# L0 cross-attention as one stream of 64 steps: bias products once per tile, weights scaled on ScalarE

## The chip, the cores and the metric

The kernel runs on one core of one Trainium2 chip. The metric is the time of one execution on the device in microseconds (us). The core has the engines TensorE (PE in the profile, its weight loads PEld), VectorE (DVE), ScalarE (ACT), GpSimd (POOL) and SyncE (SP, which here only issues transfers).

## The reference

The program is a small network of two layers over latents `x` (16 x 64 x 256) and a context `ctx_1024` (16 x 1024 x 256): cross-attention, self-attention, feed-forward, and the same three again. The change touches only the first, L0 cross-attention; the rest is left out here.

```python
def _layernorm(x, eps=1e-05):
    ...
    return (x - m) / jnp.sqrt(v + eps)

def _L0_xattn_ref(inputs_q, inputs_kv, Wq, bq, Wk, bk, Wv, bv, Wo, bo):
    H, HD = (16, 64)
    q = jnp.einsum('bsd,dhe->bshe', inputs_q, Wq) + bq
    k = jnp.einsum('bsd,dhe->bshe', inputs_kv, Wk) + bk
    v = jnp.einsum('bsd,dhe->bshe', inputs_kv, Wv) + bv
    q = q / jnp.sqrt(jnp.asarray(HD, dtype=q.dtype))
    scores = jnp.einsum('bqhd,bkhd->bhqk', q, k)
    weights = jax.nn.softmax(scores, axis=-1)
    ctx = jnp.einsum('bhqk,bkhd->bqhd', weights, v)
    return jnp.einsum('bqhd,hde->bqe', ctx, Wo) + bo

x = x + _L0_xattn_ref(_layernorm(x), ctx_1024, ...)
```

## The kernel before

The stage keeps the 1024 latents as T = 8 tiles of 128 rows (two batch elements each) and the 16 heads as 8 pairs. Keys and values are never formed: a query head is multiplied with Wk^T first ("projection", 64 to 256 columns) and then with the context itself, and the weighted average is taken over the context rows and multiplied with Wv afterwards. One step `n` covers two pairs of heads of one batch element, so a tile has STEPS1 = 8 steps and the stage has 64. The two pairs of a step are `pr` 0 and 1; each has 128 query rows against 1024 context rows.

Scores and averages run with operands split into a high and a low part of a rounded type, three passes per product (`PASSES`). The split costs work on all engines: GpSimd splits each context (`split_context`, L680), ScalarE copies the high part of projection and probabilities out of PSUM, VectorE subtracts to get the low part.

A step on TensorE consists of `scores(n, 0)` and `scores(n, 1)` (L450, 12 passes each), the `project` of the next step (L425), `average` of the step before (L475, 48 passes), two times eight transposes of the probabilities (`transposed`, L460), `values` (L485) and `query_dot_bias` (L434). The last one is the product of queries and the key bias; it shifts all scores of a row by the same amount, and the kernel takes it into the exponent's bias `nb` as the reference's arithmetic has it. VectorE finds the row maximum (`peak`, L558), makes `nb` from it in two small operations (L560, L562), takes the reciprocal of the row sum (L567), scales the weights (`weights`, L569), subtracts for the low parts (L576, L548), copies the average `u` (L581) and adds the value bias (L589). ScalarE does the exponentials (L651) and the high parts (L644, L660).

All engines work through lists written out by hand, in order, with counted semaphores. Per tile there is a loop over its eight steps, with the next step's projection already started. At the tile's end the list changes: `normed_transposed` (L402) and `queries` (L413) of the next tile, the last transposes, the next projection, then `average` and `values` of the last step alone, and the output product (L521) with the addition to `x` on VectorE (L635, L637). Only then come the next tile's scores.

Four 2-KB banks of PSUM hold the scores of the two pairs; two banks `TP` take the transposes; bank `QP` takes projection, bias products and the transposed tile, and bank `U` takes averages, values and the output product. GpSimd splits the context of batch b + 2 when the averages over batch b are through, and SyncE loads the next context when a split is done. VectorE also takes statistics of the context for a later stage (L528).

## Time and profile before

| | us |
|---|---|
| median of 3 runs (2926.53 to 2933.43) | 2931.31 |
| the profiled execution | 2928.21 |
| its span, from first to last instruction | 2926.9 |
| first score product of the stage, from the span's start | 46.53 |
| last addition to `x` of the stage begins | 1204.9 |

The profiled execution lies 3.1 us below the median. The stage that the change touches takes the first 41% of the span. In the profile a row of the time line gives start and length in us, the engine, the source line, the operation with its tiles and shapes, and in brackets the idle time of the engine before it with what ended it.
### The profile page before, as it was taken

To read this page: it belongs to the slowest core of one execution; us is meant where nothing else is said; L and a number is where in the kernel's file an instruction comes from. 1 tells how busy PE (TensorE), PEld (TensorE's weight loads), DVE (VectorE), ACT (ScalarE), POOL (GpSimd) and SP (SyncE) were. 2 spreads that over 40 slices of the span, in tenths; PEclk is the share of its full clock that TensorE was granted. 3 is DMA by queue.
4 is the path that set the end of the run, shared out by engine and by line. 5 is a ranking of instruction groups with operands and counts; after the bars stand their busy time and mean duration, and the time that the engine had idled before them with its cause. 6 is when DMAs were issued, how large, how long until landed. Compare 5 with 4: busy or idle time off the path is not lost.

```text
span 2926.9 us, 33976 instructions
## 1 busy us (share of the span) xinstructions
PE 2551.0 (87%) x13960; PEld 2032.0 (69%) x13960; DVE 1571.8 (54%) x3128; ACT 653.8 (22%) x1213; POOL 447.4 (15%) x209
## 2 busy tenths in 40 slices
PE   4989898989898989687649899998989989788779
PEld 3979797979797979565526565665656556677648
DVE  3766665757665656545465445454454554433431
ACT  1323232323232323222112111121111211222200
POOL 3222222222222221001012111121111210000000
PEclk9999999999999999877779999999999999889889
DMA  5000000000000000300000000000000000100103
GB/s 167 30 30 30 29 30 29 30 29 30 30 30 29 30 29 1 115 0 1 6 24 29 15 15 15 15 29 15 15 15 15 15 15 1 58 1 1 54 19 123
DMA packets 64649, 87.34 MB, mean 30 GB/s; under 512 B 5552, under 2 KB 55664, under 8 KB 64496
## 3 DMA queue, kind: packets, MB, share of 16 engines
q1 hardware_dynamic: 58112, 82.40, 8.4%
q10 hardware_dynamic: 6384, 2.77, 0.4%
q8 instruction: 111, 1.82, 0.3%
q14 instruction: 42, 0.34, 0.0%
HBM read 84.12 MB, written 1.05 MB: 29 GB/s over the span
## 4 chain that ended last, share of the span: by engine, by line
PE 68%; DVE 17%; issue 7%; POOL 5%; ACT 2%; ACTq 1%; DVEq 0%; POOLq 0%
PE bank L475 13%; PE bank L450 10%; PE bank L990 8%; PE bank L959 4%; PE bank L460 3%; POOL ctx_buf L1277 3%; POOL raw L1268 2%; PE bank L943 2%; PE bank L485 2%; PE bank L425 2%; DVE kcs L1115 2%; PE bank L1343 2%; PE bank L753 1%; PE bank L1023 1%; PE bank L1302 1%
## 5 line engine op out<-in xcount | busy, mean ns | idle before, releaser
L475 PE MATMUL bank<-probT_high,ctx_high 128*128 128x256 f32 x1024 | 303.0, 296 | 4.8 <-DVE probT_low L576 4.8
L475 PE MATMUL bank<-probT_low,ctx_high 128*128 128x256 f32 x1024 | 295.7, 289 | 0.0
L475 PE MATMUL bank<-probT_high,ctx_low 128*128 128x256 f32 x1024 | 295.6, 289 | 0.0
L959 PE MATMUL bank<-kcs,q_bd 128*128 128x512 f32 x512 | 235.0, 601 | 18.6 <-DVE probT L1142 11.7
L990 PE MATMUL bank<-probT,ctx_buf 128*128 128x256 f32 x1024 | 233.2, 381 | 14.5 <-DVE probT L1143 10.7
L943 PE MATMUL bank<-ctxT_buf,w_k 128*128 128x512 f32 x512 | 233.0, 598 | 0.0
L990 PEld LDWEIGHTS bank<-probT,ctx_buf 128*128 128x128 f32 x1024 | 190.8, 190 | 50.8 <-DVE probT L1143 12.6
L651 ACT ACTIVATE prob<-bank,nb 128x1024 f32<-128x1024 f32 x128 | 143.0, 1117 | 369.5 <-DVE nb L562 369.5
L660 ACT ACTIVATE probT_high<-bank 128x512 fp32r<-128x512 f32 x256 | 139.0, 595 | 380.2 <-PE bank L460 380.2
L450 PE MATMUL bank<-ctxT_high,qp_high 128*128 128x512 f32 x512 | 212.1, 414 | 0.0
L1268 POOL TENSOR_TENSOR raw<-raw,gb 128x1024 f32<-128x1024 f32 x32 | 75.2, 2349 | 880.2 <-DVE raw L1101 880.2
L475 PEld LDWEIGHTS bank<-probT_high,ctx_high 128*128 128x128 f32 x1024 | 203.2, 198 | 7.3 <-DVE probT_low L576 6.4
L475 PEld LDWEIGHTS bank<-probT_low,ctx_high 128*128 128x128 f32 x1024 | 202.8, 198 | 0.0
L475 PEld LDWEIGHTS bank<-probT_high,ctx_low 128*128 128x128 f32 x1024 | 202.7, 198 | 0.0
L450 PE MATMUL bank<-ctxT_high,qp_low 128*128 128x512 f32 x512 | 201.5, 394 | 0.0
L450 PE MATMUL bank<-ctxT_low,qp_high 128*128 128x512 f32 x512 | 201.0, 393 | 0.0
L1115 DVE TENSOR_TENSOR kcs<-bank,rope 128x512 f32<-128x512 f32 x256 | 164.3, 683 | 67.3 <-PE bank L943 67.3
L558 DVE TENSOR_REDUCE mx<-bank 128x1 f32<-128x1024 f32 x128 | 156.0, 1219 | 81.3 <-PE bank L450 80.9
L576 DVE TENSOR_TENSOR probT_low<-bank,probT_high 128x512 fp32r<-128x512 f32 x256 | 164.4, 683 | 29.3 <-ACT probT_high L660 29.1
L959 PEld LDWEIGHTS bank<-kcs,q_bd 128*128 128x128 f32 x512 | 92.0, 189 | 123.4 <-issue 99.5
L943 PEld LDWEIGHTS bank<-ctxT_buf,w_k 128*128 128x128 f32 x512 | 93.8, 191 | 93.1 <-issue 92.1
L460 PE MATMUL bank<-ident,prob 128*128 128x128 f32 x1024 | 134.1, 274 | 27.6 <-DVE probT_low L576 23.6
(278 smaller groups left out, 4350.4 us busy)
## 6 DMA issues: line engine op xcount, KB each, us to landing
ctxT_buf<-in_ctx_T SPq DMA_DIRECT2D x16, 1024.0 KB, 4.9
ctx_buf<-in_ctx SPq DMA_DIRECT2D x16, 1024.0 KB, 7.5
raw<-in_ctx SPq DMA_DIRECT2D x16, 1024.0 KB, 5.2
big<-in_L_ffn_W SPq DMA_DIRECT2D x8, 1024.0 KB, 7.6
ctxT_buf<-in_L_ffn_W SPq DMA_DIRECT2D x4, 1024.0 KB, 5.1
ctx_buf<-in_L_ffn_W SPq DMA_DIRECT2D x4, 1024.0 KB, 8.0
x<-in_x SPq DMA_DIRECT2D x1, 1024.0 KB, 5.8
big<-in_L_xattn_Wq SPq DMA_DIRECT2D x1, 1024.0 KB, 7.6
```

The source lines that it names most:

```text
L450: m = pe.matmul(banks[pr][:, cols], qp1[n % 2][a][:, k, pr * P:(pr + 1) * P], ctxT_hl[b][c][:, k, cols], start=k == 0 and a + c == 0, stop ...
L460: m = pe.transpose(TP[c // 4][:, (c % 4) * P:(c % 4 + 1) * P], prob1[pr][:, c * P:(c + 1) * P], ident[:, :])
L475: m = pe.matmul(U[:, k * 2 * P:(k + 1) * 2 * P], ctx_hl[b][a][:, c, k * P:(k + 1) * P], probT1[p][:, c, :], start=c == 0 and a + p == 0, s ...
L558: dve.tensor_reduce(mx1[pr][:, :], banks[pr][:, :], AX.X, ALU.max).then_inc(vec.up(), 1)
L576: dve.tensor_tensor(probT1[1][at], TP[hf].rearrange("p (c q) -> p c q", c=4), probT1[0][at], ALU.subtract).then_inc(pT1_lo.up(), 1)
L651: act.activation(prob1[pr][:, :], banks[pr][:, :], ACT.Exp, bias=nb1[pr][:, 0:1], scale=SCALE1, accum_out=rs1[pr][:, 0:1]).then_inc(ex1_se ...
L660: act.activation(probT1[0][at], TP[hf].rearrange("p (c q) -> p c q", c=4), ACT.Copy).then_inc(pT1_hi.up(), 1)
L943: m = pe.matmul(KPS[:, cols], w_k4[:, k, m_ * P:(m_ + 1) * P], ctxT_buf[b % 2][:, k, cols], start=k == 0, stop=k == KD - 1)
L959: pe.matmul(SPS[:, cols], q_bd4[:, part, m_, b, :], kcs4[:, part, cols], start=part == 0, stop=part == 1)
L990: m = pe.matmul(U[:, k * 2 * P:(k + 1) * 2 * P], src, probT4[s % 2][:, c, :], start=c == 0, stop=c == KC)
L1115: dve.tensor_tensor(kcs4[:, part, cols], KPS[:, cols], rope4[:, part, cols], ALU.mult).then_inc(kcs4_set.up(), 1)
L1268: pool.tensor_tensor(raw4[:, c, :], raw4[:, c, :], gb4[:, 0:1, :].broadcast_to([P, KC // 2, D]), ALU.mult).then_inc(gam4.up(), 1)
```

## The change

**One stream.** The loop over tiles is gone; one loop runs over 64 steps, and `average` and `values` of step n - 1 always lie in step n, across tile ends too. The tile's own work is spread over the steps j = 0 to 7 of a tile: the output product of the tile before at j = 1, normalising the next tile at j = 2, its transposes at j = 3, its queries in four parts at j = 4 to 7. All of these now use bank `QP`. `average` and `transposed` are cut in halves that alternate, all transposes go through one bank, and the scores of pair 1 are cut in halves around the last transposes.

**Bias products once per tile.** At the start VectorE multiplies Wq with the key bias and sums per head (`bias_weights`), which needs one more broadcast load, `bk_row1`, and a product of the two biases on TensorE. Per tile one product of `xT1` with these weights gives the bias terms of all heads (`query_dot_bias(t)`).

**Scaling.** The factor 1/8 is applied when the projection is copied out of PSUM; `nb` is one operation instead of two; the reduction returns the negative maximum. The weights are scaled by ScalarE, which also copies the average `u`; VectorE keeps the reciprocal.

```diff
@@ tiles @@
-        qbk1 = [sb(f"qbk1_{n}", [P, 2], tmp) for n in range(2)]
+        qbk1 = [sb(f"qbk1_{n}", [P, BT, M1], tmp) for n in range(2)]
...
-    QP, U, TP = bank(6), bank(7), (bank(4), bank(5))
+        wq_bk1, bk_row1 = [p[:, :] for p in prob1], attn1[:, :, :].rearrange("p m q -> p (m q)")
+    QP, U, TP = bank(6), bank(7), bank(4)
+    TP4 = (bank(4), bank(5))
@@ xattn0_tensor @@
-        def queries(t):
+        def queries(t, s):
             pe.wait_ge(xT1_set.sem, t + 1)
             if t > 0:
-                pe.wait_ge(ex1_set.sem, 2 * STEPS1 * t - 1)
...
+                pe.wait_ge(qp1_lo.sem, STEPS1 * (t - 1) + 6 + s)
+            elif s > 0:
+                pe.wait_ge(q1_set.sem, 2 * s)
+            if s == G1 - 1:
+                query_dot_bias(t)
...
+        def query_dot_bias(t):
+            pe.wait_ge(wb1_set.sem, 1)
+            for k in range(KD):
+                m = pe.matmul(QP[:, 2 * P:2 * P + 2 * M1], xT1[:, k, :], wb1[:, k, :], start=k == 0, stop=k == KD - 1)
+            m.then_inc(qb1_ps.up(), 1)
...
-        for t in range(T):
-            first, last = t * STEPS1, t * STEPS1 + STEPS1 - 1
-            scores(first, 0)
-            for n in range(first, last + 1):
...
+        for n in range(LAST1 + 1):
+            t, j = n // STEPS1, n % STEPS1
+            if n < LAST1:
+                project(n + 1)
+            if n > 0:
+                average(n - 1, 0)
+            transposed(n, 0, 0)
+            if n > 0:
+                average(n - 1, 1)
+            transposed(n, 0, 1)
+            if j == 1 and t > 0:
+                output(t - 1)
+            if j == 3 and t + 1 < T:
+                normed_transposed(t + 1)
+            if j >= 4 and t + 1 < T:
+                queries(t + 1, j - 4)
+            if n < LAST1:
+                scores(n + 1, 0, 0)
+                scores(n + 1, 0, 1)
+            transposed(n, 1, 0)
+            if n > 0:
+                values(n - 1)
+            if n < LAST1:
+                scores(n + 1, 1, 0)
+            transposed(n, 1, 1)
+            if n < LAST1:
+                scores(n + 1, 1, 1)
+        average(LAST1, 0)
+        average(LAST1, 1)
+        values(LAST1)
+        output(T - 1)
@@ xattn0_vector @@
+        def bias_weights():
+            dve.wait_ge(d_w1, 16 * N_W1)
+            dve.tensor_tensor(bb1[:, :], bq1[:, :], bk1[:, :], ALU.mult).then_inc(bb1_in.up(), 1)
+            for k in range(KD):
+                dve.tensor_tensor(wq_bk1[k], Wq1[:, k, :], bk_row1, ALU.mult).then_inc(vec.up(), 1)
+            dve.wait_ge(vec.sem, vec.n)
+            for k in range(KD):
+                m = dve.tensor_reduce(wb1[:, k, :], wq_bk1[k].rearrange("p (h e) -> p h e", e=S), AX.X, ALU.add)
+            m.then_inc(wb1_set.up(), 1)
...
-            dve.tensor_reduce(mx1[pr][:, :], banks[pr][:, :], AX.X, ALU.max).then_inc(vec.up(), 1)
+            dve.tensor_reduce(mx1[pr][:, :], banks[pr][:, :], AX.X, ALU.max, negate=True).then_inc(vec.up(), 1)
             dve.wait_ge(vec.sem, vec.n)
-            dve.tensor_scalar(nb1[pr][:, :], mx1[pr][:, :], qbk, -SCALE1, ALU.add, ALU.mult).then_inc(vec.up(), 1)
-            dve.wait_ge(vec.sem, vec.n)
-            dve.scalar_tensor_tensor(nb1[pr][:, :], qbk, SCALE1, nb1[pr][:, :], ALU.mult, ALU.add).then_inc(
+            dve.tensor_scalar(nb1[pr][:, :], mx1[pr][:, :], qbk, qbk, ALU.subtract, ALU.add).then_inc(
                 nb1_set.up(), 1)
...
-            dve.reciprocal(ri1[pr][:, :], rs1[pr][:, :]).then_inc(vec.up(), 1)
-            dve.wait_ge(vec.sem, vec.n)
-            dve.tensor_scalar(prob1[pr][:, :], prob1[pr][:, :], ri1[pr][:, 0:1], None, ALU.mult).then_inc(
-                pr1_set.up(), 1)
+            dve.reciprocal(ri1[pr][:, :], rs1[pr][:, :]).then_inc(ri1_set.up(), 1)
@@ xattn0_scalar @@
+        def weights(n, pr):
+            act.wait_ge(ri1_set.sem, 2 * n + pr + 1)
+            act.activation(prob1[pr][:, :], prob1[pr][:, :], ACT.Copy, scale=ri1[pr][:, 0:1]).then_inc(
+                pr1_set.up(), 1)
...
+        def average(n):
+            act.wait_ge(av1_ps.sem, 2 * n + 2)
+            if n > 0:
+                act.wait_ge(va1_ps.sem, n)
+            act.activation(u1[:, :, :], halves(U), ACT.Copy).then_inc(u1_set.up(), 1)
@@ scalar_program @@
         act.dma_start(bo1[:, :], everywhere("L0_xattn_bo")).then_inc(d_w1, 16)
+        act.dma_start(bk_row1, everywhere("L0_xattn_bk_row")).then_inc(d_w1, 16)
```

How the lists move, at three places. On TensorE, before, at the end of the first tile (L475 average, L413 queries, L460 transposes, L485 values, L425 projection, L434 bias products; the last rows are the average of the tile's last step):

```order
L475 MATMUL bank<-probT_high,ctx_1_low 128x256
L413 MATMUL bank<-xT,big 128x128 x16
L460 MATMUL bank<-ident,prob_0 128x128 x8
L485 MATMUL bank<-u,big 128x128 x4
L460 MATMUL bank<-ident,prob_1 128x128 x8
L425 MATMUL bank<-q_bd,big 128x128 x4
L434 MATMUL bank<-bk,q_bd 128x1 x2
L475 MATMUL bank<-probT_high,ctx_1_high 128x256
```

and now, at the seventh step of the same tile (L492 average, L479 transposes, L427 queries, L468 scores):

```order
L492 MATMUL bank<-probT_high,ctx_1_low 128x256
L479 MATMUL bank<-ident,prob_0 128x128 x4
L427 MATMUL bank<-xT,big 128x128 x4
L468 MATMUL bank<-ctxT_1_high,qp_1_high 128x512
L468 MATMUL bank<-ctxT_1_low,qp_1_high 128x512
```

Where seven short groups stood one behind the other, a quarter of the queries stands between the transposes and the scores of the next step.

On VectorE, before, from the second peak of a step to the first peak of the next (L558 peak, L560 and L562 `nb`, L567 and L569 weights, L581 `u`, L576 low part of the probabilities, L528 statistics, L589 values, L553 bias copy):

```order
L558 TENSOR_REDUCE mx_1<-bank 128x1 [waits sc1_ps]
L560 TENSOR_SCALAR nb_1<-mx_1,qbk_0 128x1 [waits vec]
L562 SCALAR_TENSOR_TENSOR nb_1<-qbk_0,nb_1 128x1 [waits vec]
L567 RECIPROCAL ri_1<-rs_1 128x1 [waits ex1_set]
L569 TENSOR_SCALAR prob_1<-prob_1,ri_1 128x1024 [waits vec]
L581 COPY u<-bank 128x512 [waits av1_ps]
L576 TENSOR_TENSOR probT_low<-bank,probT_high 128x4x128 [waits pT1_hi] x2
```

and now (L619 peak, L621 `nb`, L610 low part of the projection, L626 reciprocal, L631 low part of the probabilities, L562 statistics):

```order
L619 TENSOR_REDUCE mx_1<-bank 128x1 [waits sc1_ps]
L621 TENSOR_SCALAR nb_1<-mx_1,qbk_0 128x1 [waits vec]
L610 SCALAR_TENSOR_TENSOR qp_0_low<-bank,qp_0_high 128x512 [waits qp1_hi]
L626 RECIPROCAL ri_1<-rs_1 128x1 [waits ex1_set]
L631 TENSOR_TENSOR probT_low<-bank,probT_high 128x4x128 [waits pT1_hi]
L562 BN_STATS stats_c<-ctx_buf 128x6 [waits d_ctx]
L562 BN_STATS stats_c<-ctx_buf 128x6 x3
L631 TENSOR_TENSOR probT_low<-bank,probT_high 128x4x128 [waits pT1_hi]
L619 TENSOR_REDUCE mx_0<-bank 128x1 [waits sc1_ps]
L621 TENSOR_SCALAR nb_0<-mx_0,qbk_0 128x1 [waits vec]
L631 TENSOR_TENSOR probT_low<-bank,probT_high 128x4x128 [waits pT1_hi]
```

The scaling, the copy of `u` and the second operation of `nb` are gone; the third subtraction of a step still stands behind the next step's first peak.

On ScalarE, before, one step (L644 high part of the projection, L651 exponentials, L660 high part of the probabilities):

```order
L644 ACTIVATE qp_0_high<-bank 128x512 [waits sc1_ps,qp1_ps]
L651 ACTIVATE prob_1,rs_1<-bank,nb_1 128x1024 [waits pT1_ps,nb1_set]
L660 ACTIVATE probT_high<-bank 128x4x128 [waits pT1_ps,av1_ps]
L660 ACTIVATE probT_high<-bank 128x4x128 [waits pT1_ps] x3
L651 ACTIVATE prob_0,rs_0<-bank,nb_0 128x1024 [waits pT1_ps,nb1_set]
```

and now (L701 projection, L708 exponentials, L721 high part of the probabilities, L713 scaling, L727 `u`):

```order
L701 ACTIVATE qp_0_high<-bank 128x512 [waits sc1_ps,qp1_ps]
L708 ACTIVATE prob_1,rs_1<-bank,nb_1 128x1024 [waits pT1_ps,nb1_set]
L721 ACTIVATE probT_high<-bank 128x4x128 [waits pT1_ps,av1_ps]
L713 ACTIVATE prob_1<-prob_1,ri_1 128x1024 [waits ri1_set]
L721 ACTIVATE probT_high<-bank 128x4x128 [waits pT1_ps,av1_ps]
L727 ACTIVATE u<-bank 128x512 [waits av1_ps]
L721 ACTIVATE probT_high<-bank 128x4x128 [waits pT1_ps]
L708 ACTIVATE prob_0,rs_0<-bank,nb_0 128x1024 [waits pT1_ps,nb1_set]
L721 ACTIVATE probT_high<-bank 128x4x128 [waits pT1_ps]
L713 ACTIVATE prob_0<-prob_0,ri_0 128x1024 [waits ri1_set]
```

Two scalings and the copy of `u` have come in between the copies of a step.

## Rows read from the trace of the kernel before

**Rows 1.** The page, busy time of each engine, its share of the span, instructions.

```profile
PE 2551.0 (87%) x13960; PEld 2032.0 (69%) x13960; DVE 1571.8 (54%) x3128; ACT 653.8 (22%) x1213; POOL 447.4 (15%) x209
```

**Rows 2.** Stretches, second tile: length, busy PE, PEld, DVE, ACT, POOL, PEclk, DMA, GB/s.

```profile
197.00:341.00 144.00, 133.11 (x916) 121.52 (x916) 94.31 (x177) 41.13 (x72) 34.91 (x17) 0.99 0.09 30
```

**Rows 3.** Waits of PE from 46 to 1206: total us, times, longest; first and last.

```profile
PE bank L402 <- DVE xs L385: 30.5, 7, 4.4
...
PE bank L460 <- DVE prob L569: 4.0, 8, 1.5
```

**Rows 4.** Time line, weight loads of one step: start, length, engine, line, operation, idle before.

```profile
270.89 1.02 PEld L460 LDWEIGHTS bank<-ident,prob 128*128 128x128 f32 x8
271.88 0.19 PEld L450 LDWEIGHTS bank<-ctxT_high,qp_high 128*128 128x128 f32 x1
...
274.51 1.09 PEld L425 LDWEIGHTS bank<-q_bd,big 128*128 128x128 f32 x8
276.27 0.19 PEld L475 LDWEIGHTS bank<-probT_high,ctx_high 128*128 128x128 f32 x1 [0.67 <-DVE probT_low L576]
...
281.93 0.90 PEld L460 LDWEIGHTS bank<-ident,prob 128*128 128x128 f32 x8
282.98 0.97 PEld L485 LDWEIGHTS bank<-u,big 128*128 128x128 f32 x8
283.87 0.53 PEld L434 LDWEIGHTS bank<-bk,q_bd 128*128 128x128 f32 x4
284.32 0.19 PEld L450 LDWEIGHTS bank<-ctxT_high,qp_high 128*128 128x128 f32 x1
```

**Rows 5.** A boundary: one stretch of it, then queries and output in the time line.

```profile
308.00:312.00 4.00, 1.39 (x7) 1.39 (x8) 3.22 (x4) 0.00 (x0) 2.41 (x1) 0.76 0.21 16
...
317.85 3.73 PE L413 MATMUL bank<-xT,big 128*128 128x128 f32 x32
...
193.03 3.72 PE L521 MATMUL bank<-big,attn 128*128 128x256 f32 x16 [0.70 <-DVE attn L589]
```

**Rows 6.** Groups by line, whole span: count, busy us, mean ns, idle before.

```profile
L651 ACT ACTIVATE prob<-bank,nb 128x1024 f32<-128x1024 f32 x128 | 143.0, 1117 | 369.5 <-DVE nb L562 369.5
L660 ACT ACTIVATE probT_high<-bank 128x512 fp32r<-128x512 f32 x256 | 139.0, 595 | 380.2 <-PE bank L460 380.2
L842 ACT ACTIVATE sm<-sm 128x1024 f32<-128x1024 f32 x16 | 16.9, 1057 | 60.3 <-DVE sm L799 60.3
L576 DVE TENSOR_TENSOR probT_low<-bank,probT_high 128x512 fp32r<-128x512 f32 x256 | 164.4, 683 | 29.3 <-ACT probT_high L660 29.1
L558 DVE TENSOR_REDUCE mx<-bank 128x1 f32<-128x1024 f32 x128 | 156.0, 1219 | 81.3 <-PE bank L450 80.9
L569 DVE TENSOR_SCALAR prob<-prob,ri 128x1024 f32<-128x1024 f32 x128 | 99.6, 778 | 4.5
```

**Rows 7.** Time line of GpSimd and VectorE while a context is split.

```profile
241.25 2.39 POOL L693 TENSOR_TENSOR ctx_low<-ctx_buf,ctx_high 128x1024 fp32r<-128x1024 f32 x1
...
241.76 0.21 DVE L560 TENSOR_SCALAR nb<-mx,qbk 128x1 f32<-128x1 f32 x1
242.01 1.65 DVE L562 SCALAR_TENSOR_TENSOR nb<-qbk,nb 128x1 f32<-128x1 f32 x1
```

**Rows 8.** Time line of the start.

```profile
2.38 1.08 ACTq L1659 DMA_DIRECT2D bo<-in_L_xattn_bo  x1
...
36.10 5.90 PE L413 MATMUL bank<-xT,big 128*128 128x128 f32 x32 [0.52 <-DVE xT L534]
43.50 1.16 PE L425 MATMUL bank<-q_bd,big 128*128 128x128 f32 x8 [1.50 <-DVE q_bd L543]
...
46.53 0.48 PE L450 MATMUL bank<-ctxT_high,qp_high 128*128 128x512 f32 x1
```

**Rows 9.** One line, the addition to `x`: ns min/median/max, first and last start.

```profile
L637 DVE TENSOR_TENSOR x<-x,y x8: 424/2226/2231, 197.2 to 1204.9; 128x256 f32<-128x256 f32 x8
```

**Rows 10.** Stretch of a later stage, columns as in rows 2.

```profile
2540.00:2583.00 43.00, 38.20 (x208) 34.50 (x208) 14.49 (x32) 9.54 (x13) 0.00 (x0) 0.77 0.00 0
```

More of the change, by code:

```diff
@@ L428, in project, with scores @@
             m.then_inc(qp1_ps.up(), 1)
[L430 to L438 removed]
+        def scores(n, pr, half):
             b = n % STEPS1 // G1
[L440 removed]
+            if half == 0:
@@ new lines, in xattn0_tensor @@
+        for half in range(2):
+            scores(0, 0, half)
+        for half in range(2):
+            scores(0, 1, half)
+        for n in range(LAST1 + 1):
[18 more added lines that the diff above has]
+            transposed(n, 1, 0)
+            if n > 0:
+                values(n - 1)
[4 more added lines that the diff above has]
+                scores(n + 1, 1, 1)
@@ new lines, in xattn0_vector @@
+        peak(0, 0)
+        weights(0, 0)
+        for n in range(LAST1 + 1):
+            t, j, batch, s = n // STEPS1, n % STEPS1, n // G1, n % G1
+            peak(n, 1)
+            if n < LAST1:
+                project(n + 1)
+            weights(n, 1)
+            transposed(n, 0, 0)
+            if s == 1 and batch + 1 < B:
+                context_stats(batch + 1, range(KC // 2))
+            if s == 2 and batch + 1 < B:
+                context_stats(batch + 1, range(KC // 2, KC))
+            transposed(n, 0, 1)
+            if j == 1 and t > 0:
+                output(t - 1)
+            if j == 2 and t + 1 < T:
+                normed_tile(t + 1)
+            if j == 3 and t + 1 < T:
+                normed_transposed(t + 1)
+            if j >= 4 and t + 1 < T:
+                queries(t + 1, j - 4)
+            if j == 7 and t + 1 < T:
+                query_dot_bias(t + 1)
+            if n < LAST1:
+                peak(n + 1, 0)
+            transposed(n, 1, 0)
+            if n > 0:
+                values(n - 1)
+            if n < LAST1:
+                weights(n + 1, 0)
+            transposed(n, 1, 1)
@@ L639, in xattn0_scalar @@
+        values(LAST1)
+        output(T - 1)
     def xattn0_scalar():
@@ L663, in xattn0_scalar @@
         deviations()
         project(0)
[L665 to L677 removed]
+        exponentials(0, 0)
@@ new lines, in xattn0_scalar @@
+        weights(0, 0)
+        for n in range(LAST1 + 1):
+            if n < LAST1:
+                project(n + 1)
+            exponentials(n, 1)
+            transposed(n, 0, 0)
+            weights(n, 1)
+            transposed(n, 0, 1)
+            if n > 0:
+                average(n - 1)
+            transposed(n, 1, 0)
+            if n < LAST1:
+                exponentials(n + 1, 0)
+            transposed(n, 1, 1)
+            if n < LAST1:
+                weights(n + 1, 0)
+        average(LAST1)
```

304 lines of the change are left out of this document (131 added, 173 removed).

## The prediction, made before the change was run

> **What bounds the kernel now.** I read the page first: TensorE is busy 87% of the span [rows 1], far ahead of VectorE (54%) and ScalarE (22%). Then the stretches by tile of the first attention stage: of the 144 us of the second tile TensorE is busy 133.11 and VectorE 94.31, so in this stage TensorE sets the pace and what can be won is its idle time, its half-speed time and work that need not be there [rows 2]. The view of waits says what the idle time hangs on: seven lines, the first and last of which are shown, sum to 86 us; the first is the wait for the normalised tile (30.5 us) and no line counts more than 16 waits, one or two per tile [rows 3]. With 64 steps in the stage, TensorE's waits sit at tile boundaries, not in the steps between.
>
> The time line of one step inside a tile, taken at the weight loads, gives the pieces [rows 4]: 8 transposes 270.89 to 271.88 = 0.99; 12 score passes to 274.51 = 2.63; the projection, eight passes, at most 1.09; the 48 passes of the average 276.27 to 281.93 = 5.66; transposes again; values 282.98 to 283.87 = 0.89; the two bias products to 284.32 = 0.45. A step is thus 2 x 2.63 + 2 x 0.99 + 1.05 + 5.66 + 0.89 + 0.45 = 15.29 us of packed TensorE work (the projection is taken at 1.05, near the 1.09 that its loads span; its lower bound is 0.89, which values take with as many passes of the same shape). The same rows show one stall of 0.67: the second half of the peak had waited for GpSimd, see below.
>
> At a boundary three things are added: queries (32 passes, 3.73 us when packed), output (16 passes, 3.72), and waiting. From 308 to 312 TensorE is busy 1.39 of 4 us and its granted clock falls to 0.76 of the mean, which means part of the time at 1.2 GHz instead of 2.4; the dip follows the wait for the normalised tile [rows 5].
>
> **The change on TensorE.** The bias products leave the step: 15.29 - 0.45 = 14.84 us, written out in the new order: projection 1.05, half an average 2.83, 4 transposes 0.50, the other half 2.83, 4 transposes 0.50, scores 2.63, 4 transposes 0.50, values 0.89, half the scores 1.31, 4 transposes 0.50, the rest 1.31 (14.85 with rounding). 64 steps are 950. Per tile come output (8 x 3.72 = 30) and, for seven tiles, queries 3.73, two transposes, estimated 0.3 from 8 in 0.99, and one bias product of the kind that cost 0.45 before: 7 x 4.5 = 31. Packed sum: 950 + 30 + 31 = 1011 us.
>
> Whether it stays packed depends on one round per step. I walk it from the start of the projection: transposes begin at 3.88, 7.21, 10.34 and 13.04; scores end at 10.34, about 0.2 later the last pass has landed. VectorE then does the peak, 1.22 [rows 6], and `nb`, 0.21 [rows 7], and only behind these, in its order, the subtraction (0.68) that frees the one transpose bank: 10.54 + 1.22 + 0.25 + 0.68 + 0.1 of hand-over = 12.8, against 13.04 when TensorE wants the bank. It fits by 0.2 us: the narrowest place. The other three rounds (copy 0.60 on ScalarE, subtraction 0.68, two hand-overs) have 2.8 us or more against some 2. ScalarE per step: 2 x (1.12 + 0.19) for exponentials, 5 copies of 0.60 (projection, four transposes), one for `u`, two scalings: 2.6 + 3.6 + 2.1 = 8.3 of 14.85, and in the walk no scaling ends later than 3 us before its transposes. VectorE: two peaks, four subtractions and the projection's, 2 x 1.22 + 5 x 0.68 = 5.8, plus some 2.5 for statistics and small ones. Neither becomes the bound.
>
> **Scaling on ScalarE.** `prob` x `ri` leaves VectorE (0.78 mean) for ScalarE, where the nearest row, 128x1024 from SBUF to SBUF, takes 1.06 [rows 6]. It costs 0.28 us more per piece, 128 pieces, 36 us; below it could be nothing more than the VectorE value, above 1.12 as the exponential. I cost it at nothing, because ScalarE is idle 6.5 us per step; without that cover it would be the 36. The Trainium skill, ScalarE: Activation LUTs, Rules for kernel authors, says the opposite of this edit: multiplications belong on VectorE. Taken as a rule for the path it would give 36 us back; the rows agree about the single piece, and the walk keeps it off the path.
>
> **Stalls that stay.** First step: nothing to average covers the round of peak, exponential, scaling and split; walked as above it leaves TensorE waiting about 4 us, and half-speed scores as before add 2: 6 (4 to 10). Last step: transposes, `u`, `attn`, output and residual follow one another with a hand-over each: 7 (5 to 9). Normalising the next tile falls into GpSimd's splitting; `xs` can wait for one GpSimd operation of 2.39 [rows 7] and push the peak: 0 to 1.5 per tile, I take 0.5: 3 (0 to 10). The same accounting applied to the old stage, 64 x 15.29 + 60 + 86 of waits, leaves 34 of its 1159 us for half speed and unseen hand-overs; most of it goes with the boundaries, I keep 4 (0 to 12). Stage: 1011 + 6 + 7 + 3 + 4 = 1031.
>
> **The start gets longer.** Scores began at 46.53 after queries at 36.10 and projection at 43.50 [rows 8]. Now ScalarE's queue issues one more broadcast (its neighbour took 1.08) before the Sqrt that everything waits for: +1.1. VectorE inserts the bias weights ahead of the first queries: two products of 128x1024 and two reductions, 4 x 1.22 by the peak's row, and three small ones 0.6: +5.5. The products read two SBUF tiles while GpSimd splits the context, so each may wait up to 2.39: 0 to 4.8, I take 3. Queries go through one bank in four parts with a hand-over each: 4 x (0.93 + 0.3 + 0.9) = 8.5 plus 1.4 for the bias copies, against 7.40: +2.5. One bias product less: -0.45. Sum +11.7 (8.6 to 13.5): scores start at 58.2. The 0.5 MB broadcast also delays the context load by at most 2 us, which the inserted work hides. On SP and GpSimd nothing changes place: the splits wait for the same average under a doubled count, and the loads for the same splits.
>
> **Sum.** The stage ended at 1204.9 + 0.4 = 1205.3 [rows 9]; now 58.2 + 1031 = 1089. That is 116 us less. Everything behind it is untouched. The profiled execution took 2928.2 us, 3 below the median of 2931.3: 2928.2 - 116 = 2812. Against the median 0.2% is 6 us, about what a measurement of this kernel can tell from no change. Bounds: 4 + 5 + 0 + 0 of stalls and 8.6 at the start give 2798, and 0.16 less per projection takes another 10: 2788. On the other side 10 + 9 + 10 + 12 and 13.5 give 2835, and 0.2 us missing at the narrow place in each step adds 13: 2848.
>
> **Rivals.**
> 1. `nb` is locked out by GpSimd. Before, its second operation, which reads two SBUF tiles, waited 1.65 us inside a GpSimd split, while the first, a `tensor_scalar` of the new form's kind, ran in 0.21 in the middle of the same split [rows 7]. The new `nb` is one `tensor_scalar`, so I cost the lock at nothing. Against it: two pointer operands instead of one. If it waits, the split of every second step covers its place, and each such step loses about 1.6 at the narrow place: 32 x 1.6 = 51, time 2863. The Trainium skill, SBUF — State Buffer, Who interferes with whom, lets `tensor_scalar` enter a mode that blocks against GpSimd for a whole instruction; by that sentence alone this rival would hold, and the row at 241.76 disagrees for one element.
> 2. The boundary does not go, it spreads: output, transposes and queries share the projection's bank, and each of six hand-offs per tile costs TensorE a copy and two hand-overs, 1.3. 6 x 7 x 1.3 = 55: 2867. For it: one bank for four uses. Against it: each has most of a step before its next user.
> 3. Slower: the granted clock. With TensorE packed for 1030 us its 2.4 GHz would have to hold; late in the kernel, at 38.20 busy of 43 us, it was granted 0.77 in the mean [rows 10]. If the stream ran at 0.85, between that and full speed, the packed 1011 would become 1189, +178: 2990. It turns into a loss once the stream's mean falls under 1011 / (1011 + 116) = 0.90. Against it: the low stretches have gaps that the stream removes; the second tile's dip followed a wait.
>
> **Chances.** Forecast 0.80, rival 1 0.07, rival 2 0.07, rival 3 0.04, something better or other 0.02. The range 2788 to 2850 holds the forecast's bounds; the rivals, 0.18, lie outside. Faster 0.96, same 0.01, slower 0.03: rival 3 counts as slower in three of four.
>
> **What would show it.** Right: steps of 14.8 to 15.0 between score groups across tile ends, no dip of the granted clock after the first steps, scores first at 55 to 61, PE waits of the stage under 30 us in all, ScalarE's scaling near 1.06. Wrong: TensorE waiting at the fourth transposes behind `probT_low` in most steps (the narrow place), `nb` of 1 to 2 us (rival 1), waits on `q_bd`, `xT` or `y` (rival 2), a mean clock under 0.9 in the stage (rival 3).

## The result, and the profile after

The changed kernel took 2800.31 us in the median (2797.26 to 2801.25) against 2930.43 for the kernel before: 130 us less, ratio 0.9555 with a 95% interval of 0.9538 to 0.9571. A second set of runs later gave 2801.21 (2799.51 to 2802.31), ratio 0.9561 (0.9548 to 0.9574). The forecast was 2812, range 2788 to 2850.

The page, and the tile that answers to [rows 2] (length, busy PE, PEld, DVE, ACT, POOL, PEclk, DMA, GB/s):

```profile
PE 2487.5 (89%) x13738; PEld 1982.8 (71%) x13738; DVE 1375.2 (49%) x2823; ACT 835.7 (30%) x1405; POOL 444.7 (16%) x212
185.50:329.50 144.00, 144.00 (x1010) 132.89 (x1009) 77.32 (x157) 74.33 (x112) 41.51 (x20) 1.00 0.09 30
```

TensorE has no idle time left in 144 us that hold a tile end, where it had 11 us in [rows 2]; ScalarE took over what VectorE gave up. The waits of TensorE from 40 to 1100 us (total us, times, longest; one of 14.4 us, the first of the next stage, is left out):

```profile
PE bank L479 <- DVE probT_low L631: 4.9, 4, 2.2
PE bank L427 <- DVE xT L586: 4.1, 1, 4.1
PE bank L452 <- DVE qbk L605: 3.6, 1, 3.6
PE bank L492 <- DVE probT_low L631: 1.4, 1, 1.4
```

These and a handful of waits of 2.1 us and less make 20 us, all ahead of the stage's steps, in the first two or in the last. Only 8 of the 20 come behind the start of the first scores, where the count of 86 in [rows 3] begins. One step, at the weight loads, answers to [rows 4]:

```profile
314.38 1.09 PEld L452 LDWEIGHTS bank<-q_bd,big 128*128 128x128 f32 x8
315.39 0.19 PEld L492 LDWEIGHTS bank<-probT_high,ctx_high 128*128 128x128 f32 x1
...
324.62 0.59 PEld L479 LDWEIGHTS bank<-ident,prob 128*128 128x128 f32 x4
325.17 0.97 PEld L503 LDWEIGHTS bank<-u,big 128*128 128x128 f32 x8
...
327.33 0.59 PEld L479 LDWEIGHTS bank<-ident,prob 128*128 128x128 f32 x4
...
329.16 0.98 PEld L452 LDWEIGHTS bank<-q_bd,big 128*128 128x128 f32 x7
```

From projection to projection it is 14.78 us, with no row that waits. In the same step VectorE makes `nb` and the subtraction behind it while GpSimd starts on a split (compare [rows 7]):

```profile
326.26 1.89 POOL L762 TENSOR_TENSOR ctxT_high<-ctxT_buf,ones 128x1024 fp32r<-128x1024 f32 x1
326.31 0.27 DVE L621 TENSOR_SCALAR nb<-mx,qbk 128x1 f32<-128x1 f32 x1
326.50 0.68 DVE L631 TENSOR_TENSOR probT_low<-bank,probT_high 128x512 fp32r<-128x512 f32 x1
```

The fourth transposes start at 327.33, 0.15 after that subtraction ends: the narrow place. Single lines (ns min/median/max), for [rows 6, 7, 9]:

```profile
L621 DVE TENSOR_SCALAR nb<-mx,qbk x128: 272/273/276, 67.6 to 1052.6; 128x1 f32<-128x1 f32 x128
L713 ACT ACTIVATE prob<-prob,ri x128: 1142/1142/1153, 69.4 to 1055.4; 128x1024 f32<-128x1024 f32 x128
L648 DVE TENSOR_TENSOR x<-x,y x8: 424/425/426, 215.1 to 1076.6; 128x256 f32<-128x256 f32 x8
```

So the stage ends at 1076.6 + 0.4 = 1077.0; it ended at 1205.3 [rows 9]. Its start, for [rows 8]:

```profile
31.96 0.20 DVE L383 RECIPROCAL rstd<-sd 128x8 f32<-128x8 f32 x1 [21.99 <-ACT sd L389]
...
42.32 2.07 PE L427 MATMUL bank<-xT,big 128*128 128x128 f32 x8 [4.07 <-DVE xT L586]
...
56.19 1.78 DVE L605 SCALAR_TENSOR_TENSOR qbk<-qb_in,bb_b 128x16 f32<-128x16 f32 x1
...
61.57 0.79 PE L468 MATMUL bank<-ctxT_high,qp_high 128*128 128x512 f32 x1 [1.41 <-DVE qp_low L610]
```

The scores begin 15.0 us later than before. Between first scores and last addition lie 1015.5 us, before 1158.8: the stage gave 143 and its start took back 15.

### The profile page after: what moved, and what is told of

It is laid out like the page before. It is cut to its first block, busy times and chain, and to the rows that moved or that the text cites. A ratio compares the mean times of both kernels' runs of the same rounds, so it can differ in the third digit from the quotient of the medians.

```text
span 2798.2 us, 33859 instructions
## 1 busy us (share of the span) xinstructions
PE 2487.5 (89%) x13738; PEld 1982.8 (71%) x13738; DVE 1375.2 (49%) x2823; ACT 835.7 (30%) x1405; POOL 444.7 (16%) x212
## 4 chain that ended last, share of the span: by engine, by line
PE 73%; DVE 13%; issue 6%; POOL 5%; ACT 2%; ACTq 1%; DVEq 0%; POOLq 0%
PE bank L492 13%; PE bank L468 13%; PE bank L1061 8%; PE bank L1030 5%; PE bank L479 4%; POOL ctx_buf L1348 3%; POOL raw L1339 3%; PE bank L1014 2%; PE bank L452 2%; PE bank L503 2%; DVE kcs L1186 2%; PE bank L824 2%; PE bank L1414 2%; PE bank L427 1%; PE bank L1094 1%
## 5 line engine op out<-in xcount | busy, mean ns | idle before, releaser
L631 DVE TENSOR_TENSOR probT_low<-bank,probT_high 128x512 fp32r<-128x512 f32 x256 | 176.5, 689 | 298.5 <-ACT probT_high L721 298.5
L492 PE MATMUL bank<-probT_high,ctx_high 128*128 128x256 f32 x1024 | 298.7, 292 | 1.4 <-DVE probT_low L631 1.4
L492 PE MATMUL bank<-probT_high,ctx_low 128*128 128x256 f32 x1024 | 287.6, 281 | 0.0
L492 PE MATMUL bank<-probT_low,ctx_high 128*128 128x256 f32 x1024 | 287.6, 281 | 0.0
L721 ACT ACTIVATE probT_high<-bank 128x512 fp32r<-128x512 f32 x256 | 153.3, 599 | 405.9 <-PE bank L479 405.9
L1061 PE MATMUL bank<-probT,ctx_buf 128*128 128x256 f32 x1024 | 233.2, 381 | 14.4 <-DVE probT L1214 10.7
L468 PE MATMUL bank<-ctxT_high,qp_high 128*128 128x512 f32 x512 | 219.5, 429 | 1.4 <-DVE qp_low L610 1.4
L619 DVE TENSOR_REDUCE mx<-bank 128x1 f32<-128x1024 f32 x128 | 156.8, 1225 | 95.9 <-PE bank L468 91.7
L468 PE MATMUL bank<-ctxT_high,qp_low 128*128 128x512 f32 x512 | 202.3, 395 | 0.0
L468 PE MATMUL bank<-ctxT_low,qp_high 128*128 128x512 f32 x512 | 200.1, 391 | 0.0
L492 PEld LDWEIGHTS bank<-probT_high,ctx_high 128*128 128x128 f32 x1024 | 193.3, 189 | 2.1 <-DVE probT_low L631 2.1
L492 PEld LDWEIGHTS bank<-probT_low,ctx_high 128*128 128x128 f32 x1024 | 193.6, 189 | 0.0
L492 PEld LDWEIGHTS bank<-probT_high,ctx_low 128*128 128x128 f32 x1024 | 193.4, 189 | 0.0
L479 PE MATMUL bank<-ident,prob 128*128 128x128 f32 x1024 | 153.4, 272 | 5.5 <-DVE probT_low L631 4.9
L1292 ACT ACTIVATE prob<-bank,nb 128x1024 f32<-128x1024 f32 x64 | 71.4, 1116 | 286.7 <-DVE nb L1195 286.7
```

Source lines behind the costliest of these rows:

```text
L468: m = pe.matmul(banks[pr][:, cols], qp1[n % 2][a][:, k, pr * P:(pr + 1) * P], ctxT_hl[b][c][:, k, cols], start=k == 0 and a + c == 0, stop ...
L479: m = pe.transpose(TP[:, c * P:(c + 1) * P], prob1[pr][:, (4 * hf + c) * P:(4 * hf + c + 1) * P], ident[:, :])
L492: m = pe.matmul(U[:, k * 2 * P:(k + 1) * 2 * P], ctx_hl[b][a][:, c, k * P:(k + 1) * P], probT1[p][:, c, :], start=c + k + a + p == 0, stop ...
L619: dve.tensor_reduce(mx1[pr][:, :], banks[pr][:, :], AX.X, ALU.max, negate=True).then_inc(vec.up(), 1)
L631: dve.tensor_tensor(probT1[1][at], TP.rearrange("p (c q) -> p c q", c=4), probT1[0][at], ALU.subtract).then_inc(pT1_lo.up(), 1)
L721: act.activation(probT1[0][at], TP.rearrange("p (c q) -> p c q", c=4), ACT.Copy).then_inc(pT1_hi.up(), 1)
```

## The experiments

The table is read from the time lines of the runs: the distances between the first weight loads of neighbouring projections, one tile's eight in order (the two orders begin a tile at different places, so only sums compare across them; in the kernel before, and in the two made from it, the sums of other tiles differ by up to 3 us). The runs were made in three sets; the kernel before, run in each, had medians of 2928.51, 2929.12 and 2930.54 us, so a difference across sets is uncertain by some 2 us.

| kernel | eight steps, us | sum | median, us |
|---|---|---|---|
| before | 34.95 20.41 11.24 15.30 15.31 15.51 15.30 16.04 | 144.1 | 2930.4 |
| before, no bias products | 34.80 19.22 11.22 14.88 14.89 15.51 14.89 14.89 | 140.3 | 2892.5 |
| before, `nb` in one | 31.20 21.92 11.09 15.31 15.31 15.30 15.30 15.31 | 140.7 | 2886.5 |
| changed | 14.78 18.23 14.78 14.99 15.67 15.68 15.67 16.12 | 125.9 | 2801.2 |
| changed, bias in step | 15.15 18.59 15.15 15.36 16.04 16.04 16.04 16.49 | 128.9 | 2825.9 |
| changed, drained | 13.71 18.23 14.78 14.99 15.67 15.68 15.67 26.87 | 135.6 | 2865.3 |
| changed, scaling on VectorE | 14.78 18.23 14.78 14.99 15.67 16.51 15.68 16.90 | 127.5 | 2815.8 |
| changed, `nb` in two | 16.16 18.23 16.07 15.00 16.19 15.68 16.08 16.13 | 129.5 | 2827.5 |

**Bias products taken out of the kernel before.**

```diff
-                    query_dot_bias(n + 1)
...
-                pe.wait_ge(qb1_set.sem, n)
+                pe.wait_ge(qp1_lo.sem, n)
...
+        for n in range(2):
+            dve.memset(qbk1[n][:, :], 0.0).then_inc(vec.up(), 1)
```

> The kernel before with its 128 bias products (0.45 us per step by the weight loads) and their copies and adds taken out, and nothing else; the term query x key bias is left out of the peak's correction, which takes nothing else away. Theory (a step is packed TensorE work, so each pass taken out of it is paid back in full, boundaries stay): 64 x 0.45 = 29 us for the products, and up to 11 more where the projection's bank was held for the copy of the bias at the boundaries: 2888 to 2902 against 2930. Rival (the bias products filled time in which TensorE waited anyway; the whole 130 us comes from the boundaries): 2925 to 2932.

2892.52 us, ratio to before 0.9876 (0.9861 to 0.9891): 36 to 38 less. Ordinary steps went from 15.31 to 14.89 and the last of a tile from 16.04 to 14.89. The passes hold: 64 x 0.42 = 27. The rest, 9 to 11, is not shown to be the bank that they held, and for 5 of it the record shows another cause. The last step of seven tiles lost 1.15, 0.73 more than the others, and it loses the same 0.73 in the run with `nb` in one further down, where the bias products hold their bank as before. There the second operation of `nb` no longer meets a split, and in this run it meets fewer: before, then here,

```profile
L562 DVE SCALAR_TENSOR_TENSOR nb<-qbk,nb x128: 158/159/2222, 52.7 to 1181.4; 128x1 f32<-128x1 f32 x128
L559 DVE SCALAR_TENSOR_TENSOR nb<-qbk,nb x128: 159/160/2074, 49.3 to 1146.0; 128x1 f32<-128x1 f32 x128
```

it is long 24 times (42.7 us in all) and 15 times (31.0 us), and no longer in the step before a tile's last.

**Bias products put back into the changed kernel's steps**

```diff
+            for pr in range(2):
+                pe.matmul(bank(5)[:, 64 + pr:65 + pr], q_bd1[:, 2 * s + pr, b, :],
+                          bk1[:, 2 * s + pr:2 * s + pr + 1], start=True, stop=True)
```

> The changed kernel with two bias products of the old form put back into every step, behind the projection, into a bank that nobody reads: TensorE does the old work, no other engine does more. Theory (stream packed): 64 x 0.45 = 29 us more than the changed kernel, 2825 to 2832. Rival (the stream has slack at some round, the narrow place above all, and swallows them): 2800 to 2808. With the kernel before, the one without bias products and the changed one this makes a square of four: if the two parts of the change are independent, bias products cost the same with and without tile boundaries.

2825.91 us, ratio to before 0.9651 (0.9638 to 0.9664): 24.7 more than the changed kernel. Every step grew by 0.37, so nothing swallows them; 64 x 0.37 = 24. The square is not quite independent: 36 to 38 in the old order, 25 in the new one.

**The stream cut at the tile ends**

```diff
-            if n > 0:
+            if j > 0:
                 average(n - 1, 0)
...
-            if n < LAST1:
+            if j < 7:
                 scores(n + 1, 0, 0)
...
+            else:
+                average(n, 0)
+                average(n, 1)
+                values(n)
+                if n < LAST1:
+                    for pr in range(2):
+                        for half in range(2):
+                            scores(n + 1, pr, half)
```

The other engines' orders are cut in the same way.

> The changed kernel with its stream cut at the seven tile ends: the average and the values of a tile's last step are done before the next tile's first scores, while queries, transposes and output stay spread over the steps and the bias products stay once per tile. Theory (what the stream saves is the filling of a step by the step before it): at each cut the last step's round (copy, subtraction, u: some 3 us) and the first step's (peak, exponential, scaling, split: some 5 us as at the stream's start) lie open, with 1 to 2 us at half speed behind them: 7 x 8 to 11 = 56 to 77 us more than the changed kernel, 2856 to 2877. Rival (boundaries cost because queries and normalised tile came late and in one piece; an empty pipe is cheap): under 20 more, 2800 to 2820.

2865.33 us, ratio to before 0.9787 (0.9773 to 0.9800): 64 more than the changed kernel, inside the theory's range. The table shows where: 26.87 in place of 16.12 at the cut, then 13.71 (in other tiles 12.1) in place of 14.78, 9.0 net in the mean, times seven 63. TensorE's waits are the theory's:

```profile
PE bank L479 <- DVE probT_low L636: 32.3, 32, 2.2
PE bank L492 <- DVE probT_low L636: 11.3, 8, 1.4
PE bank L503 <- ACT u L736: 5.5, 8, 0.7
PE bank L479 <- ACT prob L722: 5.0, 8, 0.6
```

They sum to 54 against 8 on the same four in the changed kernel: 46 of the 64; where the other 18 lie, these rows do not show. The queries stayed spread, so the 64 are the price of the empty pipe alone.

**The scaling back on VectorE**

```diff
-            act.activation(prob1[pr][:, :], prob1[pr][:, :], ACT.Copy, scale=ri1[pr][:, 0:1]).then_inc(
...
+            dve.tensor_scalar(prob1[pr][:, :], prob1[pr][:, :], ri1[pr][:, 0:1], None, ALU.mult).then_inc(
```

> The changed kernel with the scaling of the weights back on VectorE (0.78 us a piece before, against 1.14 on ScalarE now), everything else in the new order. Theory (scaling is off the path on either engine, but VectorE's order carries the narrow place, where 0.05 to 0.15 us are left per step; the scaling of a second half stands ahead of the first subtraction, that of a first half ahead of the fourth): 0.3 to 0.8 us lost in a step at the fourth transposes, 20 to 50 us more, 2820 to 2850. Rival A (by the Trainium skill's rule that multiplications belong on VectorE: shorter piece, shorter step): 2780 to 2798. Rival B (hidden on both): 2798 to 2803.

2815.76 us, ratio to before 0.9610 (0.9597 to 0.9623): 14.6 more than the changed kernel, under the theory's range and outside both rivals. Its mechanism was wrong too: six of eight steps keep their length to 0.01, so the scaling fits on VectorE as such. Two steps of a tile grow by 0.8, and there one row stands out:

```profile
304.13 2.40 POOL L758 TENSOR_TENSOR ctx_low<-ctx_buf,ctx_high 128x1024 fp32r<-128x1024 f32 x1
...
304.93 2.15 DVE L628 TENSOR_SCALAR prob<-prob,ri 128x1024 f32<-128x1024 f32 x1
...
310.71 0.75 DVE L628 TENSOR_SCALAR prob<-prob,ri 128x1024 f32<-128x1024 f32 x1
```

Fourteen of the 128 scalings, two per tile, begin inside a GpSimd split and last 2.15 or 2.25 instead of 0.75: they wait for it. 7 x (0.84 + 0.78) = 11 of the 15 are these. Of the rest some 2 to 4 lie in the first two steps: they took 27.3 here, but also 22.7 and 25.2 in two runs of the changed kernel, so this part is not clear of the scatter. On ScalarE all 128 stay between 1142 and 1153 ns.

**The changed kernel once more,** without an edit

> The changed kernel as it is, beside the next three on the same chip, so that differences of half a per cent can be read against it. Every theory: 2797 to 2803.

2801.21 us. It is what the others are read against.

**The correction of the peak in two instructions again**

```diff
-            dve.tensor_scalar(nb1[pr][:, :], mx1[pr][:, :], qbk, qbk, ALU.subtract, ALU.add).then_inc(
+            dve.tensor_scalar(nb1[pr][:, :], mx1[pr][:, :], qbk, None, ALU.subtract).then_inc(vec.up(), 1)
+            dve.wait_ge(vec.sem, vec.n)
+            dve.scalar_tensor_tensor(nb1[pr][:, :], qbk, 1.0, nb1[pr][:, :], ALU.mult, ALU.add).then_inc(
```

> The changed kernel with the correction of the peak made in two VectorE instructions as before: a subtraction with one pointer, then a scalar_tensor_tensor that reads two SBUF tiles. Theory (the one-instruction form matters twice: it does not wait for GpSimd, and the narrow place has only 0.05 to 0.15 us left): 0.2 us more per step less the slack is 64 x 0.1 to 0.2 = 6 to 13 us, and where a split covers it (GpSimd is busy some 29% of the stream) a wait of about 1.1 us: 64 x 0.29 x 1.1 = 20 more, so 2810 to 2835, with waits of 1 us and more on the second instruction and on TensorE's fourth transposes. Rival (VectorE has room at this place as it had for the scaling): 2797 to 2804, and the second instruction's mean shows no lock.

2827.46 us, ratio to before 0.9647 (0.9632 to 0.9662): 26 more, within the range, but only by the lock (the wait of a VectorE instruction for a running GpSimd one). Where no split runs, a step is 14.78 or 14.79 as before: the extra instruction itself costs nothing, and the 6 to 13 us for it were wrong. The steps that grew (by 0.4 to 1.4, four per tile) hold the second instruction at up to ten times its length:

```profile
L623 DVE SCALAR_TENSOR_TENSOR nb<-qbk,nb x128: 158/159/1624, 67.5 to 1079.0; 128x1 f32<-128x1 f32 x128
PE bank L479 <- DVE probT_low L633: 26.0, 33, 2.3
```

It is long 29 times, 33.3 us in all, so 29 over its plain length; TensorE's wait at the fourth transposes rose from 4.9 to 26.0.

**The correction in one instruction, alone, in the kernel before**

```diff
-            dve.tensor_scalar(nb1[pr][:, :], mx1[pr][:, :], qbk, -SCALE1, ALU.add, ALU.mult).then_inc(vec.up(), 1)
-            dve.wait_ge(vec.sem, vec.n)
-            dve.scalar_tensor_tensor(nb1[pr][:, :], qbk, SCALE1, nb1[pr][:, :], ALU.mult, ALU.add).then_inc(
+            dve.tensor_scalar(nb1[pr][:, :], mx1[pr][:, :], qbk, qbk, ALU.subtract, ALU.add).then_inc(
```

The factor SCALE1 moves from the exponential to the copy and the subtraction of the projection and to `qbk`, the maximum is negated as it is made; the lengths of these instructions stay as they were.

> The kernel before with the one part of the change that the diff names least: the correction of the peak in one instruction instead of two (scores scaled with the projection, maximum negated, subtraction and addition of the same pointer), and nothing else. In the changed kernel two instructions cost 26 us. Theory A (the lock only costs where the new order has put the correction, between the last scores and the one transpose bank; in the old order, with two banks and each step's second half behind bias products, it is mostly covered): 0.2 to 0.7 us in one step of four and some at the boundaries, 3 to 12 us less than before, 2917 to 2926. Theory B (the lock costs the same in either order): 20 to 30 us less, 2899 to 2909.

2886.45 us, ratio to before 0.9840 (0.9827 to 0.9854): 44 less, more than either theory. I had looked at the ordinary steps, where little lay open. But of the 24 locked corrections of the kernel before (42.7 us, 39 over their plain length) one fell into the last step of each of the first seven tiles, where nothing covers it. First before, then this run, at the same boundary:

```profile
302.65 1.23 DVE L558 TENSOR_REDUCE mx<-bank 128x1 f32<-128x1024 f32 x1 [0.69 <-PE bank L450]
304.16 1.67 DVE L562 SCALAR_TENSOR_TENSOR nb<-qbk,nb 128x1 f32<-128x1 f32 x1
308.13 2.42 DVE L385 TENSOR_SCALAR xs<-x,mv,rstd 128x256 f32<-128x256 f32 x1
```

```profile
294.47 1.23 DVE L558 TENSOR_REDUCE mx<-bank 128x1 f32<-128x1024 f32 x1 [0.69 <-PE bank L450]
295.73 0.27 DVE L561 TENSOR_SCALAR nb<-mx,qbk 128x1 f32<-128x1 f32 x1
298.14 1.98 DVE L385 TENSOR_SCALAR xs<-x,mv,rstd 128x256 f32<-128x256 f32 x1
```

From peak to the end of the normalised tile it is 7.9 us before and 5.7 here. (The normalised tile `xs` itself still waits, 1.98 us for 0.41.) The three steps at a boundary lost 4.4 in the mean over seven tiles, 31 of the 41 us by which the distances from first to last projection shrank. What the 2.2 beyond this piece hang on in each boundary I did not trace further.

**The head reordered.** `d_w0`, `d_c0` are semaphores for the first weights and the first transposed context alone.

The Sqrt, `deviations()`, moves up in ScalarE's queue, the first queries get four banks.

```diff
         act.dma_start(w_o2[:, :, :], rows("L0_attn_wo")).then_inc(d_w2, 16)
+        deviations()
...
-        pe.wait_ge(d_w1, 16 * N_W1)
+        pe.wait_ge(d_w0, 16 * N_W0)
...
+            to = QP if t > 0 else bank(s)
...
-                    pe.wait_ge(split1.sem, 4 * (n // G1 + 1))
+                    pe.wait_ge(split1.sem, 4 * (n // G1) + 2)
```

> The changed kernel with its head reordered: the Sqrt stands ahead of the later loads in ScalarE's queue (it waited behind them until 31.9 us), the first queries wait only for their own weights and use four banks instead of one in turn, the bias product has a bank of its own, the first scores wait for the split of the transposed context alone. Theory (the start is a chain of queueing, not of work): normalised tile near 11, weights landed at 15 to 18, bias weights 9 to 11 us behind that with one or two waits for GpSimd, queries beside them, projection 4 to 5 more: first scores at 35 to 40 instead of 61.6, up to 4 given back where the first average waits for the later split: 2773 to 2785. Rival (the loads bound the start: Wq, WkT and the first context land no earlier than about 25, or the later loads come to be late): first scores at 50 or later, 2788 to 2800.

2768.33 us (2767.78 to 2772.09), ratio to before 0.9452 (0.9439 to 0.9464): 33 less than the changed kernel, 5 under the theory's range; the scores, too, began earlier than the 35 to 40 expected.

```profile
11.73 0.21 ACT L390 ACTIVATE sd<-sd 128x8 f32<-128x8 f32 x1
16.04 0.66 PE L414 MATMUL bank<-ident,xs 128*128 128x128 f32 x2 [16.04 <-DMA big<-in_L_xattn_WkT]
17.74 4.37 PE L427 MATMUL bank<-xT,big 128*128 128x128 f32 x24
30.64 0.60 ACT L708 ACTIVATE qp_high<-bank 128x512 fp32r<-128x512 f32 x1 [18.70 <-PE bank L452]
32.02 0.79 PE L468 MATMUL bank<-ctxT_high,qp_high 128*128 128x512 f32 x1 [1.84 <-DVE qp_low L615]
```

The weights had landed by 16, and the scores began 29.6 us earlier. The start was queueing: the Sqrt had stood behind loads that are not used for another thousand microseconds. It now runs 20.0 us earlier and the queries begin 24.6 earlier; the parts of this head were not tried one by one.

**Bias weights between the queries, bias product after the first half of the scores,** on top of the head above

```diff
         project(0)
         for half in range(2):
             scores(0, 0, half)
+        query_dot_bias(0)
```

> As the run with the reordered head, and the bias weights made between the additions to the queries, with the bias product behind the first half of the scores, since only the peak's correction needs it. Theory: TensorE no longer waits for the bias weights; first scores at 30 to 34, some 5 us earlier than with bias weights first, 2767 to 2780. Rival (the peak then waits for the correction instead, and nothing is won over the other): equal to the other within 2 us.

2773.96 us (2768.77 to 2774.74), ratio 0.9465 (0.9452 to 0.9478), 5.6 more in the median, with intervals that overlap those of the run above. The time lies in the theory's range, but nothing was won: the scores began at 31.77, only 0.25 earlier, although the projection ran 3.9 earlier, and VectorE stood idle for the bias product ahead of the peak, as the rival has it:

```profile
37.97 0.70 DVE L608 COPY qb_in<-bank 64x8 f32<-64x8 f32 x4 [3.63 <-PE bank L434]
38.98 1.23 DVE L627 TENSOR_REDUCE mx<-bank 128x1 f32<-128x1024 f32 x1
```

**Later loads one per step, bias product ahead of the scores,** on top of the run above

```diff
-        act.dma_start(b_v2[:, :], everywhere("L0_attn_bv")).then_inc(d_w2, 16)
+        late.append((b_v2[:, :], everywhere("L0_attn_bv"), d_w2))
...
                 weights(n + 1, 0)
+            if n >= 2 and late:
+                dst, src, sem = late.pop(0)
+                act.dma_start(dst, src).then_inc(sem, 16)
```

> The changed kernel with the reordered head and bias weights between the queries, the bias product now between the first projection and the first scores, and the 25 later loads of ScalarE issued one per step from the third step on instead of all ahead of the stage. In the two runs with a reordered head the copy of the first projection began at 30.6 and 30.3 us, whether the projection began at 28.1 or at 24.2, since ScalarE issued loads until then. Theory (this queue is what is late next): copy at 26 to 27, first scores at 28 to 29, 3 to 6 us less than the first of them: 2762 to 2766; and no step gets longer by the one issue of 0.5 to 1.7 us in it. Rival A (something else holds the scores, the split or the loads of the context): 2767 to 2772. Rival B (issues in the stream collide with ScalarE's copies): 25 steps by up to 0.5, 2770 to 2780.

2767.31 us (2763.74 to 2768.65), ratio 0.9439 (0.9426 to 0.9451): 34 less than the changed kernel, 1 over the theory's range. ScalarE's queue was indeed late: its copy now starts at 26.05 and the scores at 28.84, both as the theory had them. But the time is rival A's, and so is what holds the scores now, the split:

```profile
26.35 2.35 POOL L785 TENSOR_TENSOR ctxT_low<-ctxT_buf,ctxT_high 128x1024 fp32r<-128x1024 f32 x1
28.84 0.77 PE L468 MATMUL bank<-ctxT_high,qp_high 128*128 128x512 f32 x1 [1.67 <-POOL ctxT_low L785]
```

All later steps keep the changed kernel's lengths, so the loads in the stream collide with nothing. The first and the third of the reordered heads stand within each other's scatter; the second's runs (2768.77 to 2774.74) all lie above the third's (2763.74 to 2768.65), if only just. Each beats both kernels.

## Why the prediction was right, and where its sizes were off

**The stage.** The step was forecast at 14.84 and is 14.78; output costs 3.45 (18.23 - 14.78) instead of 3.72, a fourth of the queries 0.89, transposes 0.21, the bias product 0.45. Together the packed sum was 8 too high, and 1 more because it counts 64 projections where the first lies ahead of the first scores. First and last step: 61.57 plus 5.26 for packed scores would put the next projection at 66.8, it came at 68.65, and the step after it took 12.13 where projection, scores and transposes make 8.2: 5.7 lost, forecast 6. From the last projection at 1036.11 to the end are 40.9 us for 33.3 of packed work (a step, a step without projection and scores, the last average and values, the output): 7.6 lost, forecast 7. The terms for a locked `xs` (3) and for unseen hand-overs (4) came to nothing: `xs` never exceeds 0.41 in the stage. 9 + 7 is the whole distance from 1031 to 1015.5.

**The start** was forecast at 58.2 and is 61.57. The failing term is "queries go through one bank in four parts": 8.5 was counted, with 0.93 a part, but each part's eight passes took 2.05 instead of the 0.89 of the stream, so copy to last addition took 13.2. Its own rows had shown it: the queries of the old start took 5.90 [rows 8], those of a boundary 3.73 [rows 5], and 0.93 is a fourth of the latter. The bias weights came 1.8 cheaper than 8.5, as of its larger instructions none waited for GpSimd, only the small product (1.87 us); beside the larger ones it was a GpSimd subtraction that took 4.42 instead of 2.34. `qbk` waited later (1.78 us). The stage came out 15.5 shorter than forecast and the start 3.4 longer, so 3.4 of the error cancelled by luck.

**The bias products:** 64 x 0.45 = 29 was taken by the weight loads; put back they cost 0.37 a step, 25 us.

**Boundaries:** right. Draining the stream gives 64 us back, and no wait at a tile end is left, so rival 2 falls; its hand-offs all had most of a step. Rival 3 falls as well: over the whole stage the granted clock is 1.00, with TensorE busy 1006 of 1015 us,

```profile
61.57:1077.00 1015.43, 1006.19 (x7042) 928.10 (x7042) 535.44 (x1072) 510.55 (x768) 248.04 (x117) 1.00 0.09 30
```

and, since that column also read 1.00 over slow passes at the start (last section), the steps say so too: one in the last tile takes the same 14.78 us as one in the first.

**Rival 1 and the lock.** That the new `nb` would not wait for GpSimd was right, 272 to 276 ns in 128 of 128. But "I cost the lock at nothing" priced only the risk, not the gain: the old form was worth 26 us in the new order and 44 in the old one. It went unseen because the sum was made from packed work, so that every wait of before, the lock's among them, vanished in one figure. The forecast total could be near all the same, but it did not say which part of the change removes these waits. And TensorE's waits did not all sit at tile boundaries: the stall of 0.67 in [rows 4] recurs in the last step of seven tiles, the 16.04 of the table, and with `nb` in one it is 15.31.

**Scaling on ScalarE.** 1.06 was taken with 1.12 as the bound; it is 1.142. "I cost it at nothing" held, as all that points at it is one wait of 0.6 us in the first step, but the move was not idle: kept on VectorE the same kernel is 14.6 us slower, since there the scaling waits for GpSimd twice per tile. In the kernel before it waited too, 16 times, but mostly briefly (0.92 us, once 1.51), so the mean of 0.78 in [rows 6] showed little of it. The Trainium skill, ScalarE: Activation LUTs, Rules for kernel authors, would have the multiplication on VectorE; the piece is shorter there (0.75), the kernel is not.

Taken out one at a time the four parts are worth 25 (bias), 64 (tile ends), 26 (`nb`) and 15 (scaling): 130 of the stage's 143, if they add up; `nb` and the bias products are worth more in the old order (44, 36 to 38) than in the new. The rest, 13, was not tried by itself. One candidate is a pair of VectorE instructions that stood at each of the first seven tile ends before and were long there, `xs` (2.42 us, the row at 308.13) and the addition to `x` (2.23, the median of [rows 9]). Both run free in the changed kernel, the first of them

```profile
L392 DVE TENSOR_SCALAR xs<-x,mv,rstd x40: 394/406/413, 34.8 to 2661.1; 128x256 f32<-128x256 f32 x40
```

and in the drained one too (at most 0.41 and 0.43), so its 64 does not hold them. That they make up the 13 is not shown.

## What to carry to other kernels

When one engine is to be packed, price each wait that the packing removes by what caused it, and not only the sum: here two small rewrites that keep VectorE out of GpSimd's way were worth as much as a third of the whole. Look at the shortest and the longest of a group's instructions, not at its mean: in the groups above a maximum far over the shortest, beside a busy GpSimd, was a lock; for the addition to `x` even the median was a long one. It counts where nothing covers it. And when a stage runs packed, look at its head: a start that queued behind loads for later stages and behind one bank cost 30 us here, a quarter of what the whole change gave.

## What the runs showed of the hardware that was not expected

Whether a VectorE instruction waits for a running GpSimd `tensor_tensor` depended on its form and size: a 128x1 `tensor_scalar` with two pointers never (272 to 276 ns), a 128x1 `scalar_tensor_tensor` on two SBUF tiles up to 1624 ns for 159, a 128x1024 `tensor_scalar` in SBUF 2.15 to 2.25 us for 0.75, and a 128x256 one with two pointers (`xs`) 1.98 to 2.42 us for 0.41. The Trainium skill, SBUF — State Buffer, Who interferes with whom, says that a VectorE instruction with two SBUF inputs contends with a GpSimd instruction that reads SBUF, and that in a two-port mode, which `tensor_scalar` can enter, one of the two engines is blocked for the other's whole instruction; the long ones agree, and the 128x1 one shows that not every `tensor_scalar` does. That section also says that ScalarE never waits: 1142 to 1153 ns in 128 scalings agree.

Up to 65 us, eight passes into the first scores, TensorE's passes took about twice their later time (2.05 us for eight in the queries, against 0.89) while the granted clock of that stretch reads 1.00, as at 2.4 GHz:

```profile
42.30:44.40 2.10, 2.07 (x8) 1.78 (x8) 0.00 (x0) 0.00 (x0) 2.02 (x2) 1.00 0.00 0
```

There the durations of the rows decide, not the column; why the two differ is not shown.
